# A graph layer and its expert layer: expert tiles in two runs, the first from the first 24 token tiles, with the last tokens' epilogue woven between them

### What does this kernel compute?

```python
def gnn(cur, adj):                      # cur = layernorm(x): 4096 x 256; adj: 4096 x 4096
    mask = adj > 0
    head = mask.astype(adj.dtype)
    head = head / maximum(sqrt(sum(head * head, axis=-1, keepdims=True)), 1e-12)
    inc = adj + head
    return (inc @ cur) / sum(inc, axis=-1, keepdims=True)

def ffn(x, router_w, router_b, w1, b1, w2, b2):     # 8 experts, 256 -> 1024 -> 256, two of them per token
    gates = softmax(x @ router_w + router_b)
    top_vals, top_idx = top_k(gates, 2)
    top_vals = top_vals / sum(top_vals, axis=-1, keepdims=True)
    comb = einsum('tk,tke->te', top_vals, one_hot(top_idx, 8))
    hidden = relu(einsum('td,edf->etf', x, w1) + b1[:, None, :])
    eout = einsum('etf,efd->etd', hidden, w2) + b2[:, None, :]
    return einsum('te,etd->td', comb, eout)

x = x + gnn(layernorm(x), adj)
x = x + ffn(layernorm(x), ...)
```

### What was edited?

The work of the expert tiles is cut in two runs. Run one holds, for each expert, the full tiles (256 rows) that the first 24 token tiles have filled; a small table of its first 16 tiles (full_row, full_expert) is built during token tile 29. Run two holds what is left of each expert when all tokens are known; the big table of up to 39 tiles lists both runs. The engines enter the expert stage with the small table straight after token tile 31, and the remaining work (epilogue of the last tiles, choice and ranks of the last batches, the scatter of their rows, the big table) is called between the first seven expert tiles. The matrix ring is placed first in memory, so that the weights of experts 0 to 2 can come in during token tiles 30 and 31; the expert whose weights are split last is now expert 0, and its halves are written to the resident tile directly. Its second weight matrix is scaled and split within token tile 31. Hidden values get buffers of their own. In the diff, dve_scales is the last six operations of the old dve_tables, and dve_tables in its two parts builds the big table from 16 runs where it had 8 experts.

```diff
--- before.py
+++ after.py
...
+        EARLY = 16
...
+        adj_t = sb("adj_tiles", [P, RING, N], F32, st2)
         cur = sb("cur", [P, JC, 2, D], F32R, st2)
...
-        adj_t = sb("adj_tiles", [P, RING, N], F32, st2)
...
+        def expert_of(i):
+            return (i + 1) % E if is_static(i) else i + 1
+
+        def halves_of(i, which, h):
+            if is_static(i) and i == E - 1:
+                return w_res[:, 0, which, h, :]
+            return w_parts[:, h, :]
...
-        def experts_looped(eng, step):
+        def experts_looped(eng, step, after=None):
 
 
             always = lambda s: ExitStack()
             for s in range(XS):
-                step(s, s, always)
-            with eng.Fori(2, FULL_TILES // 4) as i:
+                step(s, s, always, full_expert)
+                if after is not None:
+                    after(s)
+            with eng.Fori(2, EARLY // 4) as i:
                 for u in range(4):
-                    step(i * 4 + u, 4 + u, always)
+                    step(i * 4 + u, 4 + u, always, full_expert)
+            eng.wait_ge(routed, 1)
+            with eng.Fori(EARLY // 4, FULL_TILES // 4) as i:
+                for u in range(4):
+                    step(i * 4 + u, 4 + u, always, tile_expert)
             used = eng.value_load(tiles_used[0:1, 0:1], min_val=FULL_TILES, max_val=EXPERT_TILES)
             asked = lambda s: eng.If(used > s) if s >= FULL_TILES else ExitStack()
             for s in range(FULL_TILES, EXPERT_TILES):
-                step(s, late_slot(s), asked)
+                step(s, late_slot(s), asked, tile_expert)
             return asked
...
+        def take(sp, s, r, rows_of):
+            if not is_static(s) or XS <= s < FULL_TILES + 4:
+                sp.wait_ge(product1, (s - 3) * (FC // 2))
+                sp.sem_inc(sp_waited, 1)
+                sp.wait_ge(scattered, (s - 3) * 32)
+                sp.sem_inc(sp_waited, 1)
+            row = sp.value_load(rows_of[0:1, bass.ds(s, 1)], min_val=0, max_val=TABLE_END)
+            for h in range(2):
+                sp.dma_start_transpose(x_t[:, r, :, h * P:(h + 1) * P], xs[bass.ds(row + h * P, P), 0:D].bitcast(F16)
+                                       ).then_inc(x_landed[r], 16)
+            sp.dma_start(meta[:, r, :, :], xs[bass.ds(row, TT), D:D + 2 + E].rearrange("(h p) c -> p h c", p=P)
+                         ).then_inc(meta_landed[r], 16)
+
         def sp_experts(sp):
-            def load(e):
-                sp.dma_start(w_res[:, e, :, :, :].rearrange("p m h w -> p m (h w)"), w_hl[e].rearrange("m p h w -> p m (h w)")
-                             ).then_inc(w_arrived[e % 2], 16)
...
-                             ).then_inc(meta_landed[r], 16)
-
+            sp.wait_ge(inc_ready, GROUPS * NT)
+            for s in range(2, 4):
+                take(sp, s, s, full_row)
+            sp.wait_ge(w_parted, 4 * E - 2)
+            sp.sem_inc(w_resident, 1)
+            arrived(sp, 1)
+            sp.wait_ge(transposed, GROUPS * NT)
+            load_expert(sp, 3)
             sp.wait_ge(multiplied, GROUPS * NT)
-            sp.wait_ge(w_stored, 16 * 2 * (E - 2))
-            load(0)
-            load(1)
+            for s in range(4, XS):
+                take(sp, s, s, full_row)
+            sp.wait_ge(w_stored, 16 * 2 * (E - 1))
+            sp.dma_start(b2_all[:].rearrange("p e d -> p (e d)"),
+                         b2.rearrange("(o e) d -> o (e d)", o=1).broadcast_to([P, E * D])).then_inc(b2_loaded, 16)
+            for e in range(2, E - 2):
+                arrived(sp, e)
+                load_expert(sp, e + 2)
+            arrived(sp, E - 2)
+            arrived(sp, E - 1)
+            for s in range(XS, XS + 2):
+                take(sp, s, late_slot(s), full_row)
             sp.wait_ge(bases_ready, 1)
-            for e in range(E // 2):
+            for e in range(E):
                 clear_end(sp, e)
+            for s in range(XS + 2, EARLY):
+                take(sp, s, late_slot(s), full_row)
             sp.wait_ge(routed, 1)
-            arrived(0)
-            known = [row_of(s) for s in range(2)]
             sp.wait_ge(pads_written, 16 * (E + 1))
             sp.wait_ge(row_scattered, 16 * 2 * NT)
-            for s in range(2):
-                take(s, s, known[s])
-            arrived(1)
...
-            arrived(7)
-            with sp.Fori(2, FULL_TILES // 4) as i:
+            with sp.Fori(EARLY // 4, FULL_TILES // 4) as i:
                 for u in range(4):
-                    take(i * 4 + u, 4 + u)
+                    take(sp, i * 4 + u, 4 + u, tile_row)
             for s in range(FULL_TILES, EXPERT_TILES):
-                take(s, late_slot(s))
+                take(sp, s, late_slot(s), tile_row)
...
+        def dve_full_tiles(dve, part):
             V = nc.vector
             one = slice(0, 1)
-            dve.wait_ge(multiplied, GROUPS * NT)
-            dve.wait_ge(rank_read, 2 * (NT // 4 + 1))
-            V.tensor_copy(base_i[:], base[:]).then_inc(bases_ready, 1)
...
-            V.tensor_scalar(tile_row[one], row_f[one], float(TABLE_END), None, ALU.min).then_inc(routed, 1)
-
+            if part == 0:
+                dve.wait_ge(rank_read, 2 * (NT // 4 - 2))
+                V.tensor_tensor(n_tok[one], base[one], region[one], ALU.subtract).then_inc(full_table, 1)
+                dve.wait_ge(full_table, 1)
+                V.tensor_copy(n_pad[one], n_tok[one]).then_inc(full_table, 1)
+                dve.wait_ge(full_table, 2)
+                V.tensor_scalar(n_tiles_i[one], n_pad[one], 8, None, ALU.arith_shift_right).then_inc(full_table, 1)
+                dve.wait_ge(full_table, 3)
+                V.tensor_tensor_scan(tile_end[one], ones_row[one, 0:E], n_tiles_i[one], 0.0, ALU.mult, ALU.add).then_inc(full_table, 1)
+                V.tensor_scalar(skip[one], n_tiles_i[one], -float(TT), float(REGION), ALU.mult, ALU.add).then_inc(full_table, 1)
+            if part == 1:
+                dve.wait_ge(full_table, 5)
+                V.tensor_tensor(full_ended[one], tiles_of(tile_end[one], EARLY), lanes_of(EARLY, E), ALU.is_le).then_inc(full_table, 1)
+                dve.wait_ge(full_table, 6)
+                V.tensor_tensor(full_hops[one], full_ended[one], tiles_of(skip[one], EARLY), ALU.mult).then_inc(full_table, 1)
+                V.tensor_reduce(n_ended[one, 0:EARLY], full_ended[one], AX_X, ALU.add).then_inc(full_table, 1)
+            if part == 2:
+                dve.wait_ge(full_table, 8)
+                V.tensor_reduce(hop[one, 0:EARLY], full_hops[one], AX_X, ALU.add).then_inc(full_table, 1)
+                V.tensor_scalar(full_expert[one], n_ended[one, 0:EARLY], float(E - 1), None, ALU.min).then_inc(full_table, 1)
+                dve.wait_ge(full_table, 9)
+                V.scalar_tensor_tensor(row_f[one, 0:EARLY], lanes[one, 0:EARLY], float(TT), hop[one, 0:EARLY], ALU.mult, ALU.add
+                                       ).then_inc(full_table, 1)
+                dve.wait_ge(full_table, 11)
+                V.tensor_scalar(full_row[one], row_f[one, 0:EARLY], float(TABLE_END), None, ALU.min).then_inc(full_routed, 1)
...
+        def dve_scales(dve):
...
+        def dve_tables(dve, part):
...
+        def pe_experts(pe, after_first, after_second):
+            pe.wait_ge(full_routed, 1)
+
+            def first_product(s, r, experts_of):
+                e = tile_e(pe, s, experts_of)
...
+                if is_static(s) and s < 2:
+                    pe.wait_ge(x2_ready, NT - 1 + s)
+                if is_static(s) and s == 0:
+                    pe.wait_ge(w_parted, 4 * E)
                 pe.wait_ge(h_lo_ready, s * 2 + 2)
...
+                if is_static(t) and t >= NT - 2:
+                    if t == NT - 1:
+                        sp.wait_ge(full_routed, 1)
+                        sp.wait_ge(row_scattered, (NT // 4 - 2) * 128)
+                        sp.wait_ge(inc_ready, GROUPS * t)
+                        for s in range(2):
+                            take(sp, s, s, full_row)
+                    sp.wait_ge(w_stored, 16 * 2 * (t - NT + 3))
+                    sp.wait_ge(transposed, GROUPS * t)
+                    load_expert(sp, t - NT + 3)
...
+            scatter_rows(NT // 4 - 2, 0, 8)
             low(NT - 1, 3)
-            scatter_last(NT // 4, (2, 3))
-            split_weights(E - 1, 1)
-            pool_experts(pool)
+
+            def after(s):
+                if s == 3:
+                    scatter_last(0, 3)
+                if s == 4:
+                    scatter_last(3, 6)
+                if s == 5:
+                    scatter_last(6, 8)
+
+            pool_experts(pool, after)
...
+                if is_static(i) and i == NT // 4 - 1 and u >= 2:
+                    if u == 2 and g == 2:
+                        root_weights(i, 0)
+                    if u == 2 and g == 3:
+                        high_weights(i, 0, 0)
+                        square_weights(i, 1, 0)
```

(131 more changed lines are left out.)

291 lines of the change are left out of this document (144 added, 147 removed).

### What did one profiled run look like?

How to read it: one execution, slowest core, us unless ns; L and a number is a source line. 1 busy time by engine, 2 the same in 40 slices (tenths; PEclk the granted TensorE clock), 3 DMA queues, 4 the chain that set the end, 5 groups by cost and what they waited for, 6 DMA issues and landing times.

```text
span 978.0 us, 22673 instructions
## 1 busy us (share of the span) xinstructions
PE 891.8 (91%) x6796; PEld 793.2 (81%) x6797; DVE 652.4 (67%) x1368; ACT 627.6 (64%) x1120; POOL 349.5 (36%) x262
## 2 busy tenths in 40 slices
PE   0699999999999999999998719999999999999994
PEld 0589988988888888888887608888888888888883
DVE  5768789899998998999987833434434434434432
ACT  5778777877777687768783417566566466466561
POOL 4402133534534445335352641242233232232232
PEclk9999999999999999999999959999999999999997
DMA  6974767577665866686624489953333333333352
GB/s 238 237 297 162 280 223 262 205 272 264 248 228 218 310 222 242 219 296 232 255 108 130 152 279 272 338 131 55 51 50 53 50 50 54 51 48 54 46 78 36
DMA packets 114759, 170.99 MB, mean 175 GB/s; under 512 B 62800, under 2 KB 102288, under 8 KB 106384
## 3 DMA queue, kind: packets, MB, share of 16 engines
q1 hardware_dynamic: 91040, 142.89, 44.5%
q0 software_dynamic: 13440, 18.36, 10.9%
q10 hardware_dynamic: 10224, 9.03, 2.8%
HBM read 114.23 MB, written 45.79 MB: 164 GB/s over the span
## 4 chain that ended last, share of the span: by engine, by line
PE 73%; DVE 9%; ACT 7%; issue 6%; DMA 2%; SPq 1%; ACTq 1%; POOL 0%; DVEq 0%; POOLq 0%
PE h_ps L455 20%; PE y_ps L470 19%; PE acc_ps L1332 17%; PE acc_ps L1337 9%; PE tr_ps L1317 7%; DVE adj_tiles L1035 3%; ACT mask L835 3%; ACT inc_hi L847 3%; DVE inc_lo L1050 2%; PE lg_ps L1361 1%; DMA expert_rows<-pad_rows 1%; DVE second L1167 1%; DVE stats L1003 1%; DVE tok L1082 1%; ACT w_junk L893 0%
## 5 line engine op out<-in xcount | busy, mean ns | idle before, releaser
L1332 PE MATMUL acc_ps<-cur,inc_hi 128*128 128x512 f32 x1024 | 373.2, 401 | 4.8 <-DVE inc_lo L1050 4.8
L1337 PE MATMUL acc_ps<-cur,inc_lo 128*128 128x256 f32 x1024 | 292.6, 291 | 14.8 <-DVE inc_lo L1050 14.8
L506 ACT ACTIVATE rows<-h_ps,b_scaled,relu_scale 128x256 f32<-128x256 f32 x288 | 142.4, 559 | 148.8 <-PE h_ps L455 148.4
L1332 PEld LDWEIGHTS acc_ps<-cur,inc_hi 128*128 128x128 f32 x1024 | 195.4, 191 | 45.2 <-DVE inc_lo L1050 6.6
L455 PE MATMUL h_ps<-x_t,w_resident 128*128 128x256 f16 x1728 | 196.8, 275 | 20.4 <-DMA x_t<-expert_rows 20.4
L1337 PEld LDWEIGHTS acc_ps<-cur,inc_lo 128*128 128x128 f32 x1024 | 196.2, 192 | 18.4 <-DVE inc_lo L1050 17.0
L1035 DVE SCALAR_TENSOR_TENSOR adj_tiles<-mask,rinv,adj_tiles 128x1024 f32<-128x1024 uint8 x128 | 204.8, 1600 | 0.0
L455 PEld LDWEIGHTS h_ps<-x_t,w_resident 128*128 x1728 | 170.2, 98 | 41.3 <-issue 20.5
L470 PE MATMUL y_ps<-w_resident,h_hl 128*128 x1728 | 194.4, 273 | 0.0
L1050 DVE TENSOR_TENSOR inc_lo<-tr_ps,inc_hi 128x1024 fp32r<-128x1024 f32 x128 | 155.8, 1218 | 50.7 <-ACT inc_hi L847 50.2
L544 DVE TENSOR_TENSOR h_hl<-rows,h_hl 128x1024 f16<-128x1024 f32 x72 | 88.2, 1225 | 149.0 <-ACT h_hl L513 143.8
(11 more groups left out here) (145 smaller groups left out, 584.8 us busy)
## 6 DMA issues: line engine op xcount, KB each, us to landing
adj_tiles<-in_adj_dram SPq DMA_DIRECT2D x32, 2048.0 KB, 8.2
w_in<-in_L_ffn_w_dram SPq DMA_DIRECT2D x16, 1024.0 KB, 10.3
split_weights<-w_parts SPq DMA_DIRECT2D x16, 1024.0 KB, 8.0
w_resident<-split_weights SPq DMA_DIRECT2D x8, 2048.0 KB, 10.7
x_in<-in_x_dram SPq DMA_DIRECT2D x8, 512.0 KB, 4.8
tok<-in_x_dram SPq DMA_DIRECT2D x32, 128.0 KB, 7.8
out_dram<-tok ACTq DMA_DIRECT2D x32, 128.0 KB, 1.8
rows<-token_inputs SPq DMA_DIRECT2D x7, 514.0 KB, 7.9
```

The source lines that it names most:

```text
L506: nc.scalar.activation(h_f[:, f, :], h_ps[:, f, :], ACT.Relu, bias=b1s[:, bass.ds(e, 1), f], scale=ch[:, bass.ds(e, 1)]).then_inc(relu_rea ...
L1332: return nc.tensor.matmul(acc, inc_hi[:, g % 2, j * P:(j + 1) * P], cur[:, jc, :, :].rearrange("p h d -> p (h d)"), start=(jc == 0), stop= ...
L1337: return nc.tensor.matmul(acc[:, 0:D], inc_lo[:, g % 2, j * P:(j + 1) * P], cur[:, jc, 0, :], start=False, stop=False)
```

### How long did it take before?

| | |
|---|---|
| time, median of 3 runs | 981.35 us (981.24 to 983.45) |
| profiled execution: time, span | 979.81 us, 978.0 us |
| busy in that span: TensorE | 891.8 us (91%) |
| VectorE | 652.4 us (67%) |
| ScalarE | 627.6 us (64%) |
| GpSimd | 349.5 us (36%) |
| mean granted TensorE clock | 0.974 of full |

### Faster or slower?

Change in run time: -2.5%.

| | before | after |
|---|---|---|
| time, median | 981.62 us (4 runs, 981.24 to 983.45) | 957.25 us (4 runs, 957.09 to 957.77) |
| ratio after to before | | 0.9749 (95% interval 0.9732 to 0.9766) |
| span of the profiled execution | 978.0 us | 955.9 us |
| last matrix product ends, first expert product starts | 553.91, 584.26 us | 561.01, 561.01 us |

What follows compares the result with a forecast made beforehand. The prediction took both stages as bound by TensorE, with a serial stretch between them. 30.4 + 2.6 = 33.0 us on the path, then 33.0 - 2 - 2 - 2 + 3 = 30 us gained, gave 951 us, between 944 and 961.

Steps and rivals of the forecast that it cites:

- the graph stage: First stage, up to the last matrix product: 2 us for VectorE's added work against 3 us gained, so 1 us shorter.
- the serial stretch: Between last matrix product (553.9) and first expert product (584.3): 30.4 us, all on the path and gained.
- The slow clock behind the idle time: First 96 expert matmuls: 13.1 us against 10.5 at the later pace, so 2.6 us gained.
- What goes in between: Around the handover and among the expert tiles: 2 us for TensorE's scraps and 2 us for single waits, both lost.
- TensorE's scraps: Transposes, logits and ranks beside the expert tiles: near 0.6 us each for four, about 2 us lost at full clock.
- waits: Single waits at the handover and for tight row and weight loads in the first eight expert tiles: 2 us lost.
- the forecast's way to the other side: Scatters and clearings between tiles delay row loads of tiles 8 to 15 by over 4 us each: 985 us; slower 0.03.
- The number of expert tiles: Expert stage: the count should stay, as full tiles and the rest add up to the same tiles.
- The end: From the last product to the end of the kernel: the 20 us stay.
- VectorE's added work: Small table and scales on VectorE, at 9.0 of 10 us in the window of token tile 31: 2 us lost.
- TensorE's wait in token tile 30: TensorE waited 3.7 us for VectorE in the batch's choice; take_first comes three groups later, 3 us counted as gained.

### Why was the prediction right on the gain and short on the graph stage?

The measured outcome is 957.25 us against 981.62: 24.4 us faster, by a ratio of 0.9749 (0.9732 to 0.9766). The forecast was 951 us in a range of 944 to 961, faster with a chance of 0.95. The direction and the main mechanism held: the serial stretch of 30.4 us between the two stages is gone. The step that failed is the graph stage, the first of the two, which was forecast 1 us shorter and came out 5.1 us longer. Two smaller misses nearly cancel: 1.8 us less than forecast between the expert products, and 1.3 us more at the end. So 30 - 6.1 + 1.8 - 1.3 makes the 24.4 us. That the whole distance between 951 and 957 looks like the one term is in part luck.

**The serial stretch: right.** The forecast took all 30.4 us between the last matrix product (553.9) and the first expert product (584.3) as gained. After the change the first expert product starts in the same instant as the last matrix product ends, at 561.0. This is the main cause of the outcome, and a run shows its parts. The weave is the rest of the epilogue, the choice and the scatter, called between the expert tiles. With it put back ahead of the first expert tile, and early rows and weights kept, the first expert product came 9.7 us after the last matrix product and the kernel took 965.7 us, 7.4 us more than the change by the ratios (each to the kernel before on the same chip). So 9.7 of the 30.4 us are closed by the weave and 20.7 us by having rows, weights and a table ready before the stage begins; no run separates these three.

**The slow clock behind the idle time: right.** The forecast added 2.6 us, from 13.1 us for the first 96 expert matmuls against 10.5. The granted clock was 0.57 of full from 584.3 to 590 before the change and is 1.00 at the start of the stage after it, and they now take 5.25 and 5.24 us. With the woven work put ahead of the stage they took 12.7 us again.

**What goes in between: right in kind, priced too high.** Forecast were 2 us for TensorE's scraps and 2 us for waits. The transposes, logits and ranks between the expert products take 1.3 us together (0.22 twice, 0.35 twice and 0.12), and one wait of note is left, 0.97 us for the rows of an expert tile. The chain of waits leads back from it through eight clearings of region ends, issued ahead of the row loads on the same queue, 9.4 us in all:

```profile
662.84 1.39 PE L515 MATMUL h_ps<-x_t,w_resident 128*128 128x256 f16 x11 [0.97 <-DMA x_t<-expert_rows]
```

This was the forecast's way to the other side, at over 4 us for each of eight tiles; it came once and cost 1 us, and between 0 and 1.6 us in four more profiles with the woven work in place.

**The number of expert tiles: right.** TensorE did 1,728 matmuls of each expert product before and after. The time from the first expert product to the last in the chain, 374.65 us before and 374.51 after, is equal because two things cancel: 2.6 us won from the clock, and about as much spent between the products.

**The end: 1.3 us longer, where no change was forecast.** From the chain's last product to the end it took 19.1 us before and 20.4 after. It was 20.3 to 20.5 us in every profile with the woven work in place and 19.0 with that work put ahead of the stage, so it seems to come with the weave; by what way stays open.

**The graph stage: the step that failed.** The forecast took 2 us for VectorE's added work and 3 us gained from TensorE's wait in token tile 30, so a last matrix product 1 us earlier. In the traces token tiles 29 to 31 take 5.1 us more, measured from one short VectorE operation in token tile 28 (the reciprocal of the row sums) to the end of the last matrix product: 63.3 us against 58.2. About 1 us of it is chance, as the same code took 62.2 us in the profile of the kernel with the weave undone. VectorE's load was priced as one lump of 2 us, when what counts is where its operations lie beside other engines. Three runs show what they met; "the distance" is that from token tile 28 to the last product:

- The small table was put beside GpSimd's split of a weight matrix. Two operations on 1 x 128 numbers took 2.10 us each; with the split cut to 8 of 1024 columns, 0.30 and 0.28 us. The distance shrank by 5.6 us and the kernel took 951.8 us, 4.3 us less by the ratios. In the change these operations made TensorE wait 2.74 us, and its granted clock was 0.73 in the next 10 us (0.83 to 0.87 in four other profiles with the same wait); with the split cut it was 1.00. That is where the 3 us went: the old wait of 3.68 us in token tile 30 is gone, and another stands a little earlier. Before the change, the same split had already held one operation of the main path, which took 4.41 us where 1.28 is usual, so the row was there to be read:

```profile
512.07 4.26 POOL L740 TENSOR_TENSOR w_parts<-w_in,w_parts 128x1024 f16<-128x1024 f32 x2
...
513.01 4.41 DVE L1035 SCALAR_TENSOR_TENSOR adj_tiles<-mask,rinv,adj_tiles 128x1024 f32<-128x1024 uint8 x1
```

- GpSimd's split of the last expert's first matrix began 4.8 us ahead of the end of the last product before the change, behind the work that TensorE waited for; it now begins 14.5 us ahead of it. VectorE's operations beside it took 2.68 us (1.28 alone) and 1.37 us (0.19 alone). With GpSimd's part cut for both matrices of this expert, they were at 1.28 and 0.19, the distance shrank by 2.8 us behind the mark of token tile 30, and the kernel took 953.2 us, 4.5 us less by the ratios, which leave some 2.3 us to either side.
- Both squares of its second weight matrix stand on ScalarE ahead of the high part that VectorE and TensorE wait for. With the squares cut to 8 columns, this part started at 537.2 in place of 540.2. The distance shrank by 3.1 us, of which 1.1 come ahead of the squares by chance and 2.0 are the squares'.

With all work on that second matrix cut, the distance shrank by 4.1 us (3.2 behind the mark of token tile 30) and the time by 4.1, so most of what the change added comes from this work: its scaling and both halves stood in the old serial stretch, and its squares in token tile 31 behind the high parts. The change moved all of it forward, and the forecast's sum has no term for ScalarE's and GpSimd's share. It read token tile 31 from the window from 530 to 540 of the kernel before, in which ScalarE was busy for only 3.74 of 10 us and GpSimd not at all. But the matrix products of token tile 31 ran from 540.1 to 553.9, and the next window shows ScalarE at 7.05 and GpSimd at 7.72 of 10 us:

```profile
540.00:550.00 10.00, 10.00 (x68) 9.00 (x67) 7.42 (x20) 7.05 (x12) 7.72 (x8) 1.00 0.22 82
```

So token tile 31 had less free time than that window shows, and new work went ahead of operations that were waited for.

**The start: no part of the change.** The changed kernel's profile was 2.0 us late in token tile 28, before any changed work, though the matrix ring lay elsewhere in memory by then. The kernel before with only the new placement in memory took 981.8 us against 981.4 (ratio 1.0002, 0.9991 to 1.0013), and its profile was 1.9 us late in the same way. So the two profiles differ by 22.1 us where the medians differ by 24.4; with the 2.0 us left out they differ by 24.1.

### What carries over to other kernels?

A serial stretch between two stages can be taken at its full length when the next stage's first inputs can be made ready ahead of its end; find out separately what must be ready (here 20.7 of 30.4 us) and what must only get out of the way (9.7 us). Work that is moved out of such a stretch is not free in the stage before it: price each moved operation at the place where it lands, by what waits right behind it on its engine, and by what GpSimd does in that moment. In these traces a VectorE operation with two SBUF inputs, begun beside GpSimd's split, took at least what was left of GpSimd's instruction, however small it was. And one operation with a single SBUF tensor as input did too: in the kernel before, the scaling of a token tile took 3.39 us beside the split, where 0.40 is usual.

```profile
549.11 4.26 POOL L740 TENSOR_TENSOR w_parts<-w_in,w_parts 128x1024 f16<-128x1024 f32 x2
...
550.14 3.39 DVE L1082 TENSOR_SCALAR tok<-tok,mom_b,rstd_b 128x256 f32<-128x256 f32 x1
```

### What did the runs show of the hardware?

The hold-up follows what is left of GpSimd's instruction and not the size of VectorE's: 128 numbers on one partition took 2.10 us against 0.30, and 128 x 1024 numbers 2.68 us against 1.28. GpSimd's two splits of 128 x 1024 took 4.26 us together in the kernel before and 4.61 and 5.23 us in the change.

The moment at which TensorE's clock falls during the start differs between executions of equal code. The granted clock from 54 to 58 us was 1.00 in the profile before, 0.50 in that of the same kernel with another placement, and between 0.50 and 1.00 in the six of the changed kernel and its variants. In token tile 28 these eight profiles stood between 495.7 and 499.2 us; the two with a clock of 1.00 in that window were the earliest (495.7 and 496.2).

How long the clock stays down behind one and the same wait differs too. Behind TensorE's wait of 2.7 us for the small table, the granted clock in the window from 520 to 530 was 0.73 in one profile and 0.83 to 0.87 in four others, and the time between two marks around it was 20.2 and 19.1 to 19.4 us.
